# More wide matmuls on the identity in the first merging stage of an eight-core transformer layer

## What was changed

Six matmuls on the identity with 512 columns are put between the first and the second set of gate products; they write bank 0. In chunk 0's merging, three such matmuls instead of one stand behind a group, and group 0 gets them too, so there are 21 in place of 6. They write the bank of the last group, before that group fills it.

```diff
             @block.tensor
             def _(pe):
+                WARMING, WARM_MERGES = 6, 3
+                tok_sample = ident_r[:].unsqueeze(1).to_broadcast([P, 4, P])
+
                 def gate_products():
...
                         t = pe.matmul(ps[0:rows, bank, 0:B], lhs, n_tokens[:], start=False, stop=True)
                         t.then_inc(mix_mm, 1)
+                        if bank == REP_BANK:
+
+                            for _ in range(WARMING):
+                                pe.matmul(ps[:, 0, :], ident_r[:], tok_sample, start=True, stop=True)
...
-                tok_sample = ident_r[:].unsqueeze(1).to_broadcast([P, 4, P])
...
                     merge(0, k)
                     if k == 0:
                         spread_gates()
-                    elif k < units(0) - 1:
-
-                        pe.matmul(ps[:, units(0) - 1, :], ident_r[:], tok_sample, start=True, stop=True)
+                    if k < units(0) - 1:
+
+                        for _ in range(WARM_MERGES):
+                            pe.matmul(ps[:, units(0) - 1, :], ident_r[:], tok_sample, start=True, stop=True)
```

## The computation

```python
# tokens: patches of 16x16 pixels and text, 273 rows of 512 per image
h = concatenate([tokenise(x), txt], axis=1)
h = h + attention(layernorm(h))
# feed forward with weights mixed for each image, E = 8 task vectors
x  = layernorm(h)
gh = relu(einsum('bsd,hd->bsh', x, gfc1_w) + gfc1_b)
g  = (einsum('bsh,eh->bse', gh, gfc2_w) + gfc2_b).mean(axis=1)
W1m = W1 + einsum('be,efd->bfd', g, tv_W1)
W2m = W2 + einsum('be,edf->bdf', g, tv_W2)
h1  = relu(einsum('bsd,bfd->bsf', x, W1m) + b1m)
out = einsum('bsf,bdf->bsd', h1, W2m) + b2m
return h + layernorm(x + out)  # merged gain and bias
```

## Baseline

| | us or share |
|---|---|
| median of 3 runs (lowest, highest) | 730.71 (730.14, 732.0) |
| the profiled execution | 729.2 |
| its span on the slowest core | 727.4 |
| PE busy | 672.9, 93% |
| DVE busy | 503.3, 69% |
| ACT busy | 452.1, 62% |
| POOL busy | 335.5, 46% |
| mean granted TensorE clock, slowest core | 0.943 |
| L1139 PE matmuls, all 1536 | 192.1 busy, 281 ns mean |

### Its profile

One profiled execution on the slowest core, in us unless ns is written; L12 is line 12 of the kernel. 1 busy time (PEld: TensorE's weight loads), 2 busy tenths in 40 slices (PEclk: granted clock), 3 DMA queues, 4 the chain that ended last, 5 costly groups with the idle time before them and its releaser, 6 DMA issues.

```text
span 727.4 us, 13110 instructions; the slowest of 8 cores (721.8 to 727.4 us)
## 1 busy us (share of the span) xinstructions
PE 672.9 (93%) x4736; PEld 616.3 (85%) x4736; DVE 503.3 (69%) x929; ACT 452.1 (62%) x1071; POOL 335.5 (46%) x261
## 2 busy tenths in 40 slices
PE   3688999999999899899999999999999999999980
PEld 2366877887877677799999999999999999999970
DVE  2477476467447636243778898889988899888757
ACT  2363760664287263223687878878788787887562
POOL 0321402121120200202777878778787787878315
PEclk9797999999999889956999999999999999999995
DMA  9900002100200170172847655675557755585103
GB/s 227 263 5 1 0 1 70 67 1 1 101 1 1 40 252 1 55 250 85 303 136 260 218 173 171 222 258 206 176 166 239 245 202 175 171 274 158 48 15 123
DMA packets 25218, 97.54 MB, mean 134 GB/s; under 512 B 3250, under 2 KB 3378, under 8 KB 21826
## 3 DMA queue, kind: packets, MB, share of 16 engines
q1 hardware_dynamic: 25154, 96.71, 40.8%
HBM read 89.98 MB, written 6.72 MB: 133 GB/s over the span
## 4 chain that ended last, share of the span: by engine, by line
PE 54%; DVE 2%; ACT 1%; issue 0%; DVEq 0%
PE ps L1139 25%; PE ps L1152 14%; PE ps L1173 13%; PE ps L1171 1%; DVE out_stats L1485 0%; PE ps L1202 0%; DVE tv_pool L1495 0%; DVE tv L1502 0%; PE ps L1189 0%; ACT sums L1269 0%; DVE products L1509 0%; ACT tv_pool L1257 0%; DVE tv L1509 0%; PE ps L1109 0%; DVE shifts L1480 0%
## 5 line engine op out<-in xcount | busy, mean ns | idle before, releaser
L1354 POOL TENSOR_TENSOR sums<-sums,products 128x512 f32<-128x512 f32 x210 | 273.6, 1330 | 110.3 <-ACT products L1298 97.9
L1139 PE MATMUL ps<-gates,tv 128*128 128x64 f32 x1536 | 192.1, 281 | 0.3 <-DVE ge L1388 0.3
L1139 PEld LDWEIGHTS ps<-gates,tv 128*128 128x128 f32 x1536 | 191.3, 201 | 0.9 <-issue 0.4
L1298 ACT ACTIVATE products<-tv_pool,pool_gates 128x256 f32<-128x256 f32 x420 | 187.7, 506 | 0.3 <-POOL sums L1354 0.3
L1228 ACT CAST w<-ps 128x512 fp32r<-128x512 f32 x98 | 57.5, 587 | 100.2 <-DVE ps L1415 98.0
L1173 PE MATMUL ps<-hid,w 128*128 128x274 f32 x768 | 112.7, 293 | 0.0
L1173 PEld LDWEIGHTS ps<-hid,w 128*128 128x128 f32 x768 | 102.2, 189 | 0.0
L1420 DVE TENSOR_TENSOR w<-ps,w 128x512 fp32r<-128x512 f32 x98 | 67.3, 687 | 24.1 <-ACT w L1228 23.3
L1438 DVE TENSOR_TENSOR acc<-ps,acc 128x546 f32<-128x546 f32 x120 | 83.4, 715 | 0.1
L1415 DVE TENSOR_TENSOR ps<-ps,base 128x512 f32<-128x512 f32 x98 | 67.5, 689 | 17.0 <-PE ps L1139 16.7
L323 POOL TENSOR_TENSOR h<-h,norm_bias 98x512 f32<-98x512 f32 (+1 forms) x12 | 15.0, 1283 | 136.8 <-DVE rows L756 136.8
(11 more groups left out here) (165 smaller groups left out, 925.9 us busy)
## 6 DMA issues: line engine op xcount, KB each, us to landing
tv<-tv_W SPq DMA_DIRECT2D x90, 512.0 KB, 7.4
tv_pool<-tv_W_pool SPq DMA_DIRECT2D x16, 1024.0 KB, 6.7
base<-shared_W SPq DMA_DIRECT2D x16, 512.0 KB, 6.1
raw_patches<-x SPq DMA_DIRECT2D x4, 588.0 KB, 5.3
x_scratch<-xT SPq DMA_DIRECT2D x2, 1096.0 KB, 6.1
x<-x_scratch SPq DMA_DIRECT2D x2, 1096.0 KB, 13.3
v<-w_qkv SPq DMA_DIRECT2D x2, 1024.0 KB, 15.5
tv<-tv_W SPq DMA_DIRECT2D x1, 2048.0 KB, 11.5
```

The costliest lines, as they stand in the source:

```text
L1139: m = pe.matmul(in_bank(c, k)[:, :, n * STRIPE:(n + 1) * STRIPE], lhs, gates[:], start=True, stop=True)
L1298: nc.scalar.activation(products[:, n // 2 % PRODUCTS, k], tv_pool[tc % 2][:, e], ACT.Copy, scale=pool_gates[:, 2 * pair + k, e:e + 1]).the ...
L1354: nc.gpsimd.tensor_tensor(total, total, products[:, m % PRODUCTS], ALU.add).then_inc(pooled, 1)
```

## Forecast, written ahead of the run

TensorE at its clock was taken to bound the kernel: 34.2 us become 17.1 + 0.4 + 3.3 + 1.3 = 22.1 us, saving 12.1 us, with 1 us kept back for loads. Predicted 719.5 us, range 716.5 to 728.0.

## Timing with the edit

Change in run time: +1.5%.

The changed kernel takes 742.12 us (median of 4 runs, 740.48 to 743.25), the kernel before 731.36 us: a ratio of 1.0146, with a 95% interval of 1.0119 to 1.0174. The forecast of 719.5 us, faster, is refuted. Executions in which a whole die showed a lower clock, as a few of the kernel before did too, are left out of the comparisons; one with twenty added wide matmuls, at 774.47 us, is among them.

The account below looks back on a forecast made before the run.

Parts of the forecast that it names:

- where the limit lies: From 307.0 to 341.2 us, around chunk 0's merging: TensorE bounds the kernel, its clock at 0.50 sets the pace.
- a stage at full clock gives back most of its time at the end: After merging: later stages are TensorE-bound too, so nearly all of the 12.1 us saving reaches the end, 1 us kept back.
- The small costs that do not halve with the clock: In the stretch from 307.0 to 341.2 us: small per-matmul costs, about 0.4 us on top of the halved 17.1 us.
- filling the stretch with wide matmuls keeps the clock at 1.00: From the gate products through merging: wide matmuls fill the stretch, the clock stays at 1.00, and 34.2 us become 22.1 us.
- the full-clock price of 0.22 us: Per added wide matmul at full clock: 3.3 us for 15 between merging groups, 1.3 us for six in front.
- The rival named: In merging: three wide matmuls between groups do not hold the clock, it falls anyway; about 738.5 us, slower given chance 0.18.

## Review

### Why the prediction was wrong

**The main cause.** The added wide matmuls (on the identity, with 512 columns) came too late to stop the fall of TensorE's clock and did not raise it afterwards, so they were paid for, most of them at half clock, and gave nothing. The granted clock fell to 0.50, 1.2 GHz, at 307.0 us in the kernel before, as merging began, and at 307.16 us in the changed kernel, 2.2 us before merging began. In both it stayed at 0.50 through all of merging. On the slowest core the six between the gate products cost 2.2 us, and the 15 added between the groups cost 0.425 us each, so that merging grew from 30.61 to 37.02 us. The clock then came back 5.0 us later, counted from the start of the hidden units, which cost 2.5 us more. With the 15 alone the kernel took 736.33 us, 6.0 us more than before; with the six alone 732.75 us, 2.4 us more. Both together took 742.12 us, 10.8 us more.

**Right: where the limit lies.** It was said that TensorE bounds the stage and that its clock, at half speed from 307.0 to 341.2 us, sets the pace. The trace after shows TensorE without a gap from 309.38 to 346.40 us at the same half clock. It was also right that a stage at full clock gives back most of its time at the end: with twenty wide matmuls around the gate products and one behind each of six groups, the kernel took 720.69 us, 9.7 us less than before. The small costs that do not halve with the clock were put too low, at 0.4 us for the whole stretch: merging alone, with the same matmuls, took 30.61 us at half clock and 16.15 us at full clock, 0.85 us more than the half.

**The step that failed: filling the stretch with wide matmuls keeps the clock at 1.00.** The six stand behind a pause of 1.4 us and the first gate products. They began at 306.36 us on the slowest core, and the clock fell at 307.16 us, 0.8 us later and in their middle. The fall came 3.5 us after the last wide matmul of the attention part, as it had without them (303.50 to 307.0 before, 303.66 to 307.16 after; 3.3 to 3.7 us on the eight cores of both). With the same six moved ahead of the gate products, right behind the pause, the clock held 1.9 to 2.0 us into merging on every core and then fell; that kernel took 736.47 us. With ten ahead and ten between, it held through the whole merging on all eight cores of one profiled execution, at 721.92 us, while three other executions took 735.78 to 737.16 us with one core behind. So the place matters, and six were too few even in the better place. Whether ten ahead alone would do was not tested, so number and spread stay unseparated.

**Beside it: what the three between the groups are for.** The forecast counted them at the full-clock price of 0.22 us, and its rival took them for what might or might not hold the clock. They are not needed to hold it: with the twenty around the gate products and none behind any group, all eight cores of the profiled execution went through merging at 1.00, in 14.76 us. That kernel took 715.84 and 717.75 us in two executions of four, and 728.74 and 732.65 us in the others, where two cores had a lower clock. And they do not raise a fallen clock: in the changed kernel TensorE stayed at 0.50 through all seven triples.

**The rival named came near the outcome, but with the wrong reason and a term missing.** The forecast said that if merging with three wide matmuls between did not hold the clock, the time would be about 738.5 us: 6.4 us for the 15 and 1.3 us for the six. The reason was not that one. The clock had fallen before merging began, and with twenty wide matmuls around the gate products merging with three between ran at 1.00 on all eight profiled cores. The 15 cost what it said. The six cost 2.2 us, since most of them ran at half clock. The missing term is the return of the clock: 8.5 us after the hidden units began instead of 3.5 us, which costs 2.5 us from there to the end (392.3 against 389.8 us on core 4). Seven cores had the late return; core 2 had it 2.1 us after they began and needed 2.2 us less to its end. Neither half of the change has it alone: the return came 4.3 to 4.7 us after the hidden units began with the six, and 3.7 to 3.9 us with the three.

**What stays open.** What decides between an early and a late return was not tested; in the changed kernel it goes with the time from the fall to the start of the hidden units, 38.9 us on core 2 and 39.0 to 39.5 us on the others. Why single cores fall in some executions of the kernels with twenty wide matmuls was not settled either. With one behind each group, core 6 fell 3.0 us after the second ten had ended, while seven cores with the same sequence did not.

### What to carry to other kernels

Before adding work to keep TensorE's clock up, find in the windows the moment at which it falls and what the engine did just before, and put the work there and ahead of it; here six wide matmuls that began 0.8 us before the fall bought nothing and cost 2.2 us. Test holding and raising apart, since a stream that keeps a full clock may not bring back a fallen one. On eight cores the slowest sets the time, so a remedy that works on seven is worth little in that execution: with twenty wide matmuls and three behind each group, 735.9 us instead of 721.9 us when one core had a mean clock of 0.944 and the others 0.965 or more. So look at all executions, and not at the best.

### What the runs showed of the hardware that was not expected

**One stream, two lasting clocks.** Merging with one wide matmul behind each of six groups took 30.61 us at 0.50 where it began at 0.50 (3.3 us from the start of a group to that of the matmul behind it), and 16.15 us at 1.00 where it began at 1.00 on seven cores (1.7 us). With three wide ones between it was 37.02 us at 0.50 and 19.60 us at 1.00. So the same matmuls kept 1.00 where twenty wide ones around the gate products had kept it up to there, and in no trace did they raise 0.50 within this stage. With only six wide ones ahead of the gate products the clock was lost after the first group, so what the stream keeps depends on what went before. In the kernel before, the clock rose 3.5 us after the hidden units, matmuls of 274 columns, had begun.

The Trainium skill, "TensorE: Matmul & The Clock Gate", section "What's actually happening", says that the default state is throttled and that activity releases the throttle. The runs agree as to the hidden units, after whose start the clock came back on every core. For merging in the changed kernel the measurement decides: TensorE was busy all the time from 309.38 to 346.40 us, and its clock stayed at 0.50.

**A wide matmul's price nearly follows the clock.** A further one costs 0.425 us at 0.50 (from 1.42 us for three and 0.57 us for one), and 0.23 us at 1.00 (0.77 us for three, 316.83 to 317.60, and 0.31 us for one), a little over the half.

**The return can be late.** The clock came back 3.5 us after the start of the hidden units before the change, and 8.3 to 8.8 us after it on seven cores of the changed kernel. The eighth ran the same matmuls and had it back 2.1 us after, so the difference lies in how they lie in time and not in what they are.
